# Layer statistics taken tile by tile in the stage of the product before, in a four-layer graph network

### What is the reference?

```python
xn = _layernorm(x)
x = x + gnn(xn, src, dst, ...) + mix(xn, ...)     # the mix of layer 3 has two layernorms of its own
x = x + ffn(_layernorm(x), ...)                   # in every layer; that of layer 2 ends with:
    # h = relu(x @ W1m.T + b1m); res = x + h @ W2m.T + b2m
    # return (res - mean(res)) * rsqrt(var(res) + 1e-5) * lng + lnb
def _layernorm(x, eps=1e-5):
    m = mean(x, -1); v = var(x, -1)
    return (x - m) / sqrt(v + eps)
```

### What does the change do?

The `bn_stats` of seven normalisations move into the stage before: each tile's follows the addition that finishes the tile, after a wait for that addition. The five other normalisations with means keep theirs. In `dense` and in the merge of layer 2, the statistics carry the semaphore that frees the bank; in the last turn of the layer 0 experts they follow it.

```diff
 def layernorm_T(..., row_squares=None, stats_done=False):
                     if row_squares is None:
-                        for t in range(NT):
-                            last = dve.bn_stats(stats[:, t, :], src[:, t, :])
-                        link(last)
+                        if not stats_done:
+                            for t in range(NT):
+                                last = dve.bn_stats(stats[:, t, :], src[:, t, :])
+                            link(last)
...
-        def dense(srcT, n, dst, k_blocks=KD, row=None, add=None, scale=None, add2=None):
+        def dense(srcT, n, dst, k_blocks=KD, row=None, add=None, scale=None, add2=None, with_stats=False):
 
             def evac(eng, u, b, link):
+                last = update(eng, u, b, link)
+                if not with_stats:
+                    return last
+                link(last)
+                return eng.bn_stats(stats[:, u, :], dst[:, u, :])
+
+            def update(eng, u, b, link):
...
 def expert_products(n0, W, evac_on, evac, store=None, extra=None, x_stats=False):
                                     evac(eng, t, u, SLOTS * i + j, i, stored).then_inc(banks_free, 1)
+                                    if x_stats and not more and j == SLOTS - 1:
+                                        eng.wait_ge(banks_free, per * i + u + 5)
+                                        eng.bn_stats(stats[:, t, :], x[:, t, :])
...
             def residual(dve, t, b, link):
                 link(dve.tensor_tensor(res[:, t, :], bank(b), xn[:, t, :], ALU.add))
-                return dve.tensor_tensor(res[:, t, :], res[:, t, :], b2_all[:], ALU.add)
+                link(dve.tensor_tensor(res[:, t, :], res[:, t, :], b2_all[:], ALU.add))
+                return dve.bn_stats(stats[:, t, :], res[:, t, :])
...
                     link = chain(dve, dve_chain)
-                    for t in range(NT):
-                        last = dve.bn_stats(stats[:, t, :], res[:, t, :])
-                    link(last)
```

More of the change, by code:

```diff
@@ L489, in _, with layernorm_T @@
                     ring.issue(sp, ring.used + SLOTS)
-        def layernorm_T(src, dst, dstT, eps=1e-5, scale=None, bias=None, tokens=None, extra=None, row_squares=None):
+        def layernorm_T(src, dst, dstT, eps=1e-5, scale=None, bias=None, tokens=None, extra=None, row_squares=None,
+                        stats_done=False):
             root = rstd if row_squares is None else row_squares
@@ L1584, in _, with expert_products @@
                                           .to_broadcast([TP, NT, NE]), ALU.mult)
-                def expert_products(n0, W, evac_on, evac, store=None, extra=None):
+                def expert_products(n0, W, evac_on, evac, store=None, extra=None, x_stats=False):
                     turns, per = NE // SLOTS, NT * SLOTS
@@ L1670, in add_expert @@
                         op0=ALU.mult, op1=ALU.add)
-                expert_products(first["L0_exp"], I["L0_ffn_experts"], "vector", add_expert)
+                expert_products(first["L0_exp"], I["L0_ffn_experts"], "vector", add_expert, x_stats=True)
             with ExitStack() as c:
@@ L1688, in build @@
             xs = sbuf(c_adj, "xs", [TP, 2, NT, D], F16, side="right")
-            layernorm_T(x, xn, xT, tokens=xs)
+            layernorm_T(x, xn, xT, tokens=xs, stats_done=True)
             with ExitStack() as c:
@@ L1758, in build @@
             transposes(k, aT, KD)
-            dense(aT, first["L1_proj"], x, row="L1_mix_b", add=x)
+            dense(aT, first["L1_proj"], x, row="L1_mix_b", add=x, with_stats=True)
         def top_two(c, gate, bias_row, srcT, blocks, comb, softmax_first, pk=None, w=None):
@@ L1928, in experts @@
             ring.issued = ring.high = ring.low = ring.used = n0 + NE
-        layernorm_T(x, xn, xT)
+        layernorm_T(x, xn, xT, stats_done=True)
         with ExitStack() as c:
@@ L1956, in build @@
                  weights={0: [n]})
-            dense(hT, n, x, k_blocks=2, row="L1_bs2", add=x, scale=0.5)
+            dense(hT, n, x, k_blocks=2, row="L1_bs2", add=x, scale=0.5, with_stats=True)
         MB = 4
@@ L2079, in build @@
             transposes(y, yT, KD)
-            dense(yT, first["L2_out"], x, row="L2_out_b", add=x, add2=xn)
-        layernorm_T(x, xn, xT)
+            dense(yT, first["L2_out"], x, row="L2_out_b", add=x, add2=xn, with_stats=True)
+        layernorm_T(x, xn, xT, stats_done=True)
         with ExitStack() as c:
@@ L2353, in build @@
             transposes(q3, yT, KD)
-            dense(yT, first["L3_proj"], y, row="L3_proj_b", add=v)
-            layernorm_T(y, v, yT, 1e-3, COL0["L3_n2_g"], COL0["L3_n2_b"])
+            dense(yT, first["L3_proj"], y, row="L3_proj_b", add=v, with_stats=True)
+            layernorm_T(y, v, yT, 1e-3, COL0["L3_n2_g"], COL0["L3_n2_b"], stats_done=True)
             pr, dst, src_of = feat_units(first["L3_mlp1"], hT, yT, KD)
@@ L2359, in build @@
                  weights={0: [first["L3_mlp1"]]}, frees={11: 1})
-            dense(hT, first["L3_mlp2"], x, row="L3_mlp_b2", add=x, add2=y)
-        layernorm_T(x, xn, xT)
+            dense(hT, first["L3_mlp2"], x, row="L3_mlp_b2", add=x, add2=y, with_stats=True)
+        layernorm_T(x, xn, xT, stats_done=True)
         with ExitStack() as c:
```

### What did one profiled run look like?

The page is one execution under the profiler, slowest core; times in us unless marked ns, Lnnn a source line. Parts: engine busy times, 40 slices in busy tenths (PEclk is TensorE's granted clock), DMA queues, the critical chain, the costliest instruction groups (busy, mean ns, idle before and its releaser), DMA issues.

```text
span 4541.2 us, 47770 instructions
## 1 busy us (share of the span) xinstructions
PE 3424.2 (75%) x15936; PEld 1986.5 (44%) x15936; DVE 2137.1 (47%) x3440; ACT 1264.1 (28%) x2625; POOL 1590.1 (35%) x1460
## 2 busy tenths in 40 slices
PE   2756987789845979779887777776853799659994
PEld 1533543355433645545454422223532455336662
DVE  5399988733465353345430033333444212436663
ACT  1302865310110013313212200005120331327772
POOL 1077004477775047776015177770000000020002
PEclk9956995599867989879989899998976898869997
DMA  2000001110110011001136466671031000036664
GB/s 71 6 1 1 1 1 67 64 34 10 22 22 15 25 50 29 20 10 37 37 100 212 142 197 196 200 189 38 19 103 55 5 28 5 1 92 211 227 218 151
DMA packets 181370, 330.74 MB, mean 73 GB/s; under 512 B 45754, under 2 KB 66222, under 8 KB 180834
## 3 DMA queue, kind: packets, MB, share of 16 engines
q1 hardware_dynamic: 95250, 176.12, 11.7%
q0 software_dynamic: 70944, 123.23, 10.7%
q10 hardware_dynamic: 15024, 29.40, 1.8%
HBM read 269.64 MB, written 58.58 MB: 72 GB/s over the span
## 4 chain that ended last, share of the span: by engine, by line
PE 57%; DVE 13%; POOL 8%; DMA 8%; issue 5%; ACT 4%; SPq 2%; DVEq 1%; ACTq 1%; POOLq 0%; PEldq 0%; PEld 0%
PE ps L329 24%; PE ps L338 10%; PE ps L1320 4%; PE ps L2535 4%; PE ps L1445 4%; DMA rel_table<-rel_out 4%; POOL gathered L1986 3%; PE ps L2038 2%; POOL pair_hot L1190 2%; PE ps L1380 2%; DMA gathered<-rel_table,index_stage 2%; PE ps L2258 1%; PE ps L325 1%; DVE stats L551 1%; POOL kind_hot L1193 1%
## 5 line engine op out<-in xcount | busy, mean ns | idle before, releaser
L329 PE MATMUL ps<-weights_split,xT 128*125 128x512 f16 (+1 forms) x3240 | 713.6, 382 | 45.2 <-ACT rel_out L2051 29.9
L329 PEld LDWEIGHTS ps<-weights_split,xT 128*125 128x125 f16 x3240 | 442.3, 140 | 304.6 <-issue 43.7
L2038 PE MATMUL ps<-gathered,weighted_hot 128*125 128x512 f32 x704 | 342.5, 634 | 152.5 <-DMA gathered<-rel_table,index_stage 131.4
L771 POOL DMA_INDIRECT edge_table<-record_stage,slot_stage x320 | 401.3, 1254 | 121.9 <-issue 86.4
L1986 POOL DMA_INDIRECT gathered<-rel_table,index_stage x352 | 358.4, 1018 | 204.8 <-DVE index_stage L1995 105.8
L979 POOL DMA_INDIRECT count_stage<-count_table,row_stage x352 | 356.4, 1013 | 134.1 <-issue 99.2
L2038 PEld LDWEIGHTS ps<-gathered,weighted_hot 128*125 128x125 f32 x704 | 132.9, 198 | 361.8 <-issue 285.6
L148 DVE TENSOR_TENSOR weights_split<-weights_in,weights_split 128x2048 f16<-128x2048 f32 (+1 forms) x55 | 124.1, 2268 | 328.4 <-ACT weights_split L135 328.4
L338 PE MATMUL ps<-xT,weights_split 128*128 128x417 f16 (+1 forms) x1296 | 243.8, 352 | 26.7 <-DVEq L268 12.5
L1320 PE MATMUL ps<-chunk_hot,lane_field 125*128 125x416 f16 x1280 | 229.5, 342 | 18.0 <-DVE lane_field L1292 18.0
L2443 POOL DMA_INDIRECT rel_table<-xn,place x20 | 23.8, 1190 | 618.6 <-SPq L268 612.8
(11 more groups left out here) (508 smaller groups left out, 6006.2 us busy)
## 6 DMA issues: line engine op xcount, KB each, us to landing
weights_in<-in_L_ffn_we SPq DMA_DIRECT2D x68, 1024.0 KB, 5.5
rel_table<-rel_out ACTq DMA_DIRECT2D x80, 250.0 KB
weight_sums<-weight_rows SPq DMA_DIRECT2D x10, 1220.7 KB
weight_parts<-weight_sums POOLq DMA_DIRECT2D x10, 1220.7 KB, 23.0
weights_in<-in_L_ffn_W SPq DMA_DIRECT2D x18, 512.0 KB, 4.6
group_rows<-rel_table SPq DMA_DIRECT2D x17, 512.0 KB, 6.0
pick_table<-group_out ACTq DMA_DIRECT2D x17, 512.0 KB, 5.3
weights_in<-in_L_ffn_experts SPq DMA_DIRECT2D x8, 1024.0 KB, 5.4
```

What stands on the lines that cost most here:

```text
L329: last = pe.matmul(dst, srcT[:, a, k, tile_of(t)], w[:, b, k, :], start=start, stop=stop and k == k_blocks - 1 and a == 1)
L771: pool.indirect_dma_start(edge_table, bass.IndirectOffsetOnAxis(ap=slot_stage[:, b, j:j + 1], axis=0), record_stage[:, b, j, :], None).the ...
L2038: last = pe.matmul(bank(s), hot[:, s, j, :], got[:, s, j, :], start=j == 0, stop=j == GJ - 1)
```

### What were the times without the change?

| | |
|---|---|
| time, median of 3 | 4547.56 us (4541.11 to 4547.62) |
| profiled execution, its span | 4542.92 us, 4541.2 us |
| busy share PE, DVE, ACT, POOL | 75%, 47%, 28%, 35% |
| chain: PE, DVE, POOL, DMA, issue | 57%, 13%, 8%, 8%, 5% |
| one `bn_stats` of 125 x 512, median | 0.676 us |
| `bn_stats` blocks that the change touches, start | 1632.24, 1957.11, 2278.45, 3285.29, 3418.30, 3871.80, 3965.34 us |
| granted clock 2278 to 2300 us, 3252 to 3285 us | 0.60, 0.95 |

### Faster or slower?

The kernel now needs 0.65% less time.

| | before | after |
|---|---|---|
| time, median (lowest to highest) | 4543.34 us (4538.46 to 4547.62), 6 runs | 4515.31 us (4508.44 to 4518.53), 6 runs |
| ratio of the times | | 0.9935, 95% interval 0.9923 to 0.9948 |
| profiled execution's span | 4541.2 us | 4516.8 us |

The kernel is faster. The medians differ by 28.0 us and the two profiled spans by 24.4 us; the interval holds both (24.4 us is a ratio of 0.9946).

What follows compares the result with a forecast made beforehand. TensorE was taken to bound the stages feeding the normalisations and to stand still during the statistics; 25.5 - 1 - 0.7 = 23.8 us of gain gave 4524 us, range 4516 to 4533 us.

Steps and rivals of the forecast that it cites:

- the two other places: Expert merge of layer 2 and layer 0 experts: no gain, forecast to lose 1 us and 0.7 us.
- the five products: Stages where TensorE is the bound: nine of ten statistics hide, 5.1 us back each, 25.5 us in all.
- the merge's loss: Expert merge, VectorE the bound: statistics cost 7.5 us less some 0.5 us, against 6.03 us saved; 1 us lost.
- ScalarE's table load: At the five products: the square root may now wait for its 1.28 us load; 0.2 us off each gain.
- The feared stall of TensorE by that release in all seven stages: Waits and later bank release make all seven pay 7.5 us for 6.04 us saved: about 10 us more, 4558 us.
- The experts of layer 0: Normalisation behind them waits for weights, so statistics are off the path; last tile's adds 0.7 us ahead of the edges' load.
- the 0.5 us that was to come back: In the expert merge: some 0.5 us off the statistics' 7.5 us, because fewer tiles meet GpSimd.
- The transfers: Transfers that follow are issued behind the same gates and move with them; no term of their own.

### Why was the prediction nearly right in the gain and missed the time?

The main cause of the measured outcome: in five products the ten statistics, 6.04 us each time with TensorE at rest, went behind TensorE's work, and only the last tile's is left. With those five alone the kernel took 4515.77 us against 4541.75 us, 26.0 us less, and each of the five gave 5.16 to 5.44 us in three traces; with the two other places changed alone it took 4543.50 us, no less than before. The full change, timed again beside 17 runs of the kernel before, took 4517.64 us, 24.1 us less; forecast were 23.8 us. That the two agree within 0.3 us is in part luck: the five products were put 0.6 us too low and the merge's loss 0.5 us too low.

- **The five products: right.** They were to give 5.1 us each, 6.04 us less one tile's statistics and 0.2 us for ScalarE's table load. They gave 26.1 us together against 25.5 us; 0.26 us of the 5.44 us at the projection of layer 1 show also in a trace where that place is unchanged. The pitch of TensorE in the output product of layer 2 stayed at 3.09 us a tile: VectorE's work per tile, two additions and one statistics of about 0.7 us, is shorter, and the later release of the bank stalls nothing there. In the tightest, the shared expert's second product, it stayed at 1.8 us. The feared stall of TensorE by that release in all seven stages, 10 us more in all, did not come; only in the merge does TensorE wait for the statistics.
- **The experts of layer 0: right.** Their normalisation waits for weights: its second split on ScalarE started at 1641.99 us before and at 1642.12 us after, though the root was ready 6 us earlier. The last tile's statistics put off the load of the edges by 0.72 us in all three traces that have them there, forecast 0.7 us. The product behind the normalisation came 0.73, 1.69 and 0.67 us later in these traces, and 0.47 us later in one where the experts are unchanged, so what goes beyond 0.72 us is when the loads land.
- **The merge of layer 2: right in sign, one step wrong.** It was to lose 1 us: 7.5 us for the statistics, less 0.5 us since fewer tiles meet GpSimd's additions, against 6.03 us saved. It lost 1.5 us (25.5 to 27.0 us in every trace that has the change, 25.5 us without it). The step that failed is the 0.5 us that was to come back. Fewer tiles met them, three instead of six at the full slowdown, but VectorE's addition of two operands in SBUF (the memory that both engines read) took 1.55 us in them instead of 1.04 us, against 0.69 us undisturbed: 3 x 0.86 = 2.6 us where it had been 6 x 0.35 + 0.17 = 2.3 us, so 0.3 us were lost. The statistics cost 0.70 us each, 7.0 us and not 7.5 us, and 0.3 us that the forecast didn't have came at the gate: the aggregates start 1.05 us after the last statistics, where the block of statistics started 0.78 us after the last addition. The Trainium skill, "GPSIMD Engine Reference", section "Specifications", says that GpSimd shares its SBUF interfaces with VectorE and contends with VectorE's instructions that have two SBUF inputs; the trace agrees, as the addition with one input in PSUM stayed at 0.67 us. The next product of TensorE, 86 us behind the merge's first, came only 0.6 to 0.8 us later in these traces, as the row of loads between was shorter; it was so by 1.0 us with the statistics taken four times over too, so that is not the change's doing.
- **The predicted time: the step that failed is the base it was counted from, and the range around it.** Forecast were 4524 us, between 4516 and 4533 us; the measured 4515.31 us lie 0.7 us below. 23.8 us were taken from 4547.56 us, a median of three runs. Six runs gave 4543.34 us and 17 later ones 4541.75 us, with single runs from 4534.45 to 4546.46 us: the base lay 4 to 6 us high. From 4543.34 us the same gain leads to 4519.5 us, which is inside the range. The other 4.2 us down to 4515.31 us are a difference of medians in the first comparison (28.0 us) that its traces don't show at the places (23.9 us) and that did not come back when the change was timed again (24.1 us). The range reached 8 us down, which the base alone used up by half, while single runs of one kernel stretch over 12 us.
- **The transfers: a term put at nothing.** The forecast took the transfers behind the gates to move with them. They did not in full: the stretch of 877 us in the graph part of layer 2 and just behind it, which the change does not touch, differed from before by +2.1, +3.0, -1.3, +0.7 and +1.5 us in the five other traces (twice the full change, the five products alone, the two other places alone, the statistics four times over). The signs differ between kernels that have the same five products changed, so most of this is spread and no effect of the change; the range had no term for it.
- **No hidden gain was found.** If each microsecond at the head of these stages had counted for 1.17, taking the statistics four times over should have cost 148 us; it cost 126.7 us, against 127 us by simple addition. What the two first medians differed by beyond the sum is most likely the spread between executions; that is argued from the traces' spread and the second comparison, and not shown by a run of its own. A repeating gain below some 2 us stays open, as the times can't resolve it.

### What carries over to other kernels?

Work of one engine at the head of a stage, with the others at a gate, counts in full; spread over the stage before, it costs only its last piece, if that engine has room in every tile's pitch and nothing else (here a weight load) ends later. Compare the pitches before moving it: with 3.09 us of TensorE against 2.1 us of VectorE it hides, while with VectorE as the bound (1.67 us a tile) it costs more than it frees, since 0.7 us with a wait replaces 0.6 us in an unbroken row. Where effects of half a per cent are forecast, take the base from many runs, and give the range at least the spread that single runs show.

### What did the runs show that was not expected?

The slowdown of VectorE beside GpSimd is not a fixed time per addition: in the merge it was 0.35 us before and 0.86 us after. The traces show what sets it, namely when VectorE's addition starts within GpSimd's. Timelines, GpSimd and VectorE, before and then after:

```profile
3404.20 1.72 POOL L2205 TENSOR_TENSOR x<-x,lnb_all 125x512 f32<-125x512 f32 x1
3405.43 1.04 DVE L2199 TENSOR_TENSOR res<-res,b_all 125x512 f32<-125x512 f32 x1
```

```profile
3389.67 1.27 POOL L2218 TENSOR_TENSOR x<-x,lnb_all 125x512 f32<-125x512 f32 x1
3389.94 1.55 DVE L2211 TENSOR_TENSOR res<-res,b_all 125x512 f32<-125x512 f32 x1
```

In both, VectorE's addition ends 0.55 us after GpSimd's: 3405.92 and 3406.47 us, 3390.94 and 3391.49 us. It does so in all 30 slowed additions of the six traces, within 0.01 us. Before, it starts 0.49 us before GpSimd's end and takes 0.49 + 0.55 = 1.04 us; with the statistics in between it falls 1.00 us before that end and takes 1.55 us. So what VectorE loses follows from how much of GpSimd's addition is left when its own is due, and work put in between shifts that. GpSimd pays too: its additions take 1.26 us alone and 1.71 to 1.78 us where they start while one of these is under way.

The same work can begin at either level of TensorE's clock when its stage shifts by some us. In the second MLP product of layer 3 before, the first tile ran at the full clock, 2.4 GHz; after, at 1.2 GHz in part. Busy time and granted clock of that stretch, before and then after (stretch, us, busy time of PE, PEld, DVE, ACT, POOL, PEclk, DMA share, GB/s):

```profile
3932.50:3937.00 4.50, 4.41 (x19) 2.47 (x20) 1.18 (x2) 1.06 (x1) 0.00 (x0) 1.00 0.00 0
```

```profile
3912.30:3917.50 5.20, 5.13 (x14) 2.57 (x14) 0.24 (x1) 1.06 (x1) 0.00 (x0) 0.67 0.00 0
```

That costs 1.69 us, the same in all three traces that have the change at this place. It is not the statistics beside the product that cost it: with them left at the head of the stage, but taken four times over, the same 1.69 us appear, and with only the experts and the merge changed they don't. In the kernel after, the clock fell 1.0 us into this product, behind an idle stretch of TensorE of 2.16 us; before, the same 2.16 us brought no fall. The fall, after:

```profile
3912.40:3913.30 0.90, 0.90 (x4) 0.52 (x5) 0.00 (x0) 0.90 (x1) 0.00 (x0) 1.00 0.00 0
3913.40:3916.70 3.30, 3.30 (x9) 1.84 (x8) 0.00 (x0) 0.02 (x1) 0.00 (x0) 0.50 0.00 0
```

The stage ahead of it, the first MLP product, had run its first 2.8 us at 1.2 GHz in the kernel after, against 4.5 us before, and so was 0.84 us shorter. Its two levels, before and then after:

```profile
3902.60:3907.10 4.50, 4.50 (x14) 1.93 (x15) 0.00 (x0) 1.30 (x2) 0.00 (x0) 0.50 0.00 0
3907.20:3931.00 23.80, 23.23 (x132) 12.58 (x130) 6.54 (x11) 13.09 (x23) 0.00 (x0) 1.00 0.00 1
```

```profile
3883.30:3886.00 2.70, 2.70 (x9) 1.12 (x10) 0.00 (x0) 1.12 (x1) 0.00 (x0) 0.50 0.00 0
3886.10:3910.00 23.90, 23.90 (x137) 13.06 (x135) 6.54 (x11) 12.77 (x22) 0.00 (x0) 1.00 0.00 1
```

The Trainium skill, "TensorE: Matmul & The Clock Gate", says in "What's actually happening" that the gate follows how busy TensorE has lately been. The fall behind an idle stretch agrees with that; why the same idle stretch brings it in one kernel and not in the other is not shown by these runs. Such shifts partly cancel (-0.84 us in the first MLP product against +1.69 us in the second) and stand outside the seven places of the sum.
